# Balanced expert layer: its norm, transposes and router products moved into the loop before it

**Profiler page.** How to read it: one execution, slowest core, us unless ns; L and a number is a source line. 1 busy time by engine, 2 the same in 40 slices (tenths; PEclk the granted TensorE clock), 3 DMA queues, 4 the chain that set the end, 5 groups by cost and what they waited for, 6 DMA issues and landing times. The chain is left out here.

```text
span 1156.4 us, 25326 instructions; the slowest of 8 cores (1139.4 to 1156.4 us)
## 1 busy us (share of the span) xinstructions
PE 884.0 (76%) x10092; PEld 738.2 (64%) x10092; DVE 726.1 (63%) x1995; ACT 430.3 (37%) x1032; POOL 282.4 (24%) x310
## 2 busy tenths in 40 slices
PE   5579968379993877878877999977596788955448
PEld 2346758269992565656655799956465778935437
DVE  4648865623432899957996499857656952137753
ACT  2346862124441234432212644423158733230012
POOL 1333442032204844430001144412302510000000
PEclk9778999569997988988986999978698977975559
DMA  6250002631212650000000000000000043000000
GB/s 145 80 171 3 3 3 78 218 50 49 52 26 53 170 186 3 3 1 1 1 1 0 2 2 1 2 1 0 1 1 1 1 148 125 1 2 4 4 1 7
DMA packets 23236, 46.26 MB, mean 40 GB/s; under 512 B 10558, under 2 KB 17904, under 8 KB 22320
## 3 DMA queue, kind: packets, MB, share of 16 engines
q1 hardware_dynamic: 21248, 40.05, 11.6%
q0 software_dynamic: 1872, 4.59, 2.1%
HBM read 39.29 MB, written 5.34 MB: 39 GB/s over the span
## 5 line engine op out<-in xcount | busy, mean ns | idle before, releaser
L653 ACT ACTIVATE f_hidden<-psum,f_slot_w 128x128 f32<-128x128 f32 x138 | 38.3, 376 | 35.9 <-PE psum L612 33.0
L623 PE MATMUL psum<-f_slot_w,f_hidden 128*128 128x192 f32 x276 | 51.0, 335 | 0.7 <-issue 0.7
L679 DVE TENSOR_TENSOR f_y<-psum,f0b_w 128x192 f32<-128x192 f32 x23 | 8.2, 357 | 65.4 <-PE psum L623 65.4
L623 PEld LDWEIGHTS psum<-f_slot_w,f_hidden 128*128 128x128 f32 x276 | 44.2, 190 | 3.6 <-issue 0.9
L580 POOL DMA_INDIRECT f_x_sorted<-normed_x,f_holder x23 | 24.3, 1055 | 86.5 <-PE psum L599 51.6
L857 DVE BATCH_NORM_STATS2 bn_stats<-residual 128x6 f32<-128x192 f32 x100 | 35.9, 360 | 11.8 <-POOL residual L1149 8.8
L348 PE MATMUL psum<-f_xt,f_w 128*128 128x256 f32 x168 | 42.6, 404 | 0.5 <-PEq L1047 0.5
L2876 PE MATMUL psum<-a_w,a_weighed_t 128*128 128x192 f32 x160 | 32.1, 353 | 13.9 <-ACT a_weighed_t L2928 13.9
L1767 POOL TENSOR_TENSOR a_ku<-a_kernel,a_u_scale 128x768 f32<-128x768 f32 x1 | 1.5, 1478 | 160.2 <-DVE a_top L1743 160.2
L1389 PE MATMUL psum<-f_xt,f_wqk 128*128 128x128 f32 (+1 forms) x256 | 37.4, 297 | 3.9 <-DVE f_probs_blocks L1507 3.9
L1198 PE MATMUL psum<-a_w,a_xt 128*128 128x384 f32 (+1 forms) x128 | 39.5, 457 | 0.9 <-DVE a_by_sin L1310 0.9
(11 more groups left out here) (523 smaller groups left out, 2568.9 us busy)
## 6 DMA issues: line engine op xcount, KB each, us to landing
f0b_w<-in_f0b_w SPq DMA_DIRECT2D x1, 5376.0 KB, 19.9
f0a_w<-in_f0a_w SPq DMA_DIRECT2D x1, 4632.0 KB, 17.7
f_w<-in_f_w SPq DMA_DIRECT2D x1, 4096.0 KB
tok_x<-in_tok_x SPq DMA_DIRECT2D x4, 896.0 KB, 13.4
f2late_w<-in_f2late_w SPq DMA_DIRECT2D x1, 3072.0 KB, 13.2
routed_y<-f_y SPq DMA_DIRECT2D x23, 96.0 KB, 1.6
normed_x<-f_xn SPq DMA_DIRECT2D x16, 96.0 KB, 1.7
f_w<-in_f_w SPq DMA_DIRECT2D x1, 1280.0 KB, 18.3
```

The source lines that it names most:

```text
L623: last = pe.matmul(ps[:, Y_BANK, 0:D], hid[:, s % 2, f * P:(f + 1) * P], w2s[:, s % RING, f, :], start=(f == 0), stop=(f == NF - 1))
L653: act.activation(hid[:, s % 2, f * P:(f + 1) * P], ps[:, HIDDEN_BANK + f, 0:P], ACT.Gelu, bias=own1[:, s % RING, SLOT_W1 - NF + f:SLOT_W1 ...
```

**Timings so far.**

| what | value |
|---|---|
| median of 3 runs | 1163.54 us (1158.86 to 1189.75) |
| the profiled execution, its own time | 1158.36 us |
| its span in the profile (core 1) | 1156.4 us |
| spans of the 8 cores | 1139.4 to 1156.4 us |
| busy, share of the span: PE / PEld / DVE / ACT / POOL | 76% / 64% / 63% / 37% / 24% |

**Computes.**

```python
# end of the first part: x is normalised over E, then
x = gelu(x * eg + ebt)
y = einsum('bnkE,kDE->bnkD', x, ew2) + eb2
h = h + h2 + einsum('bnkD,bnk->bnD', y, rg)
# second part, on flat = layernorm(h)
logits = flat @ router_w.T
probs = softmax(logits, axis=-1)
topk_probs, topk_idx = top_k(probs, 2)
importance = probs.sum(axis=0)
running = 1 + (1 - 0.9) * (importance - 1) + 0.01
balanced = topk_probs / running[topk_idx]
balanced = balanced / balanced.sum(axis=-1, keepdims=True)
outs = einsum('tei,ehi->teh', silu(einsum('th,eih->tei', flat, w1)), w2)
h = h + (outs at topk_idx * balanced).sum(axis=1)
```

**Change tried.**

`route_tiles` is no longer used for this layer (it stays for the last one). `OwnExpertTiles` does its work for each tile inside the second loop of `routed_experts`: GpSimd adds epsilon to the variance, raises it to the power -0.5 and normalises the tile, three iterations behind `weigh`; TensorE transposes it four behind and makes the router products five behind; ScalarE copies the transposed tile out of PSUM; VectorE takes all scores once at the end. The own tiles' transposes and the scores have their buffers from earlier on. The load of the second expert weights (`f2late`) is issued at the start of the block of `routed_experts`, and those of the last layer in the block of `experts`.

```diff
--- before.py
+++ after.py
@@ -335,6 +335,11 @@
         gate = k.buffer(mem, "gate", [P, 2, N]) if w1_up is not None else None
 
         with nc.Block() as block:
+            @block.sync
+            def _(sp):
+                for other in alongside:
+                    k.fetch(sp, other)
+
             @block.tensor
             def _(pe):
...
@@ -421,17 +426,21 @@
         gate_ready.passed(G * E * NF)
 
 
-def moe(k, tag, E, F, kind, top, func, gated=False, second=None, alongside=()):
+def moe(k, tag, E, F, kind, top, func, gated=False, second=None, ahead=None, alongside=()):
 
 
     w = k.w[tag]
     with ExitStack() as mem:
         sb = lambda name, shape: mem.enter_context(k.nc.sbuf_tensor(f"{tag}_{name}", shape, F32))
-        xt, W = sb("xt", [P, NC, OWN * P]), sb("weights", [P, k.T, E])
-        route_tiles(k, tag, W[:, :, :], xt, alongside)
+        if ahead is None:
+            xt, W = sb("xt", [P, NC, OWN * P]), sb("weights", [P, k.T, E])
+            route_tiles(k, tag, W[:, :, :], xt)
+        else:
+            xt, W = ahead.xt, ahead.W
         chooser = Router(k, W[:, :, :], E, kind, mem, w["lower"], top, bank=7, own=OWN)
         k.T = OWN
-        experts(k, E, F, xt, w["w1"], k.w[second or tag]["w2"], W, func, chooser, second or tag, w1_up=w["up"] if gated else None)
+        experts(k, E, F, xt, w["w1"], k.w[second or tag]["w2"], W, func, chooser, second or tag, w1_up=w["up"] if gated else None,
+                alongside=alongside)
         chooser.finished()
 
@@ -970,6 +979,82 @@
             s.passed(T)
+class OwnExpertTiles:
+
+
+    TURN_BANK, SCORE_BANK = 0, 4
+
+    def __init__(self, k, ctx, E):
+        self.k, self.E = k, E
+        sb = lambda name, shape: ctx.enter_context(k.nc.sbuf_tensor(f"f2_{name}", shape, F32))
+        self.xt, self.W = sb("xt", [P, NC, OWN * P]), sb("weights", [P, T, E])
+
+    def begin(self, mem):
+        k = self.k
+        sb = lambda name, shape: mem.enter_context(k.nc.sbuf_tensor(f"f2_{name}", shape, F32))
+        self.XN, self.XR = sb("xn", [P, 2, D]), sb("x_turned", [P, 2, NC, P])
+        self.minus_half = sb("minus_half", [P, 1])
+        self.ones_ready, self.noted, self.inverse_ready, self.var_ready = k.count("o_ones_ready"), k.count("o_noted"), k.count("o_inverse_ready"), k.count("o_var_ready")
+        self.xn_ready, self.x_turned = k.count("o_xn_ready"), k.count("o_x_turned")
+        self.xt_ready, self.scored = k.count("o_xt_ready"), k.count("o_scored")
+
+    def turned(self, t, rows):
+        return self.xt[0:rows, :, t * P:(t + 1) * P] if t < OWN else self.XR[0:rows, t % 2, :, :]
+
+    def ones(self, dve):
+        dve.memset(self.minus_half[:, :], -0.5)
+        dve.memset(self.xt[C:P, :, :], 1.0)
+        dve.memset(self.XR[C:P, :, :, :], 1.0).then_inc(self.ones_ready.sem, 1)
+
+    def normalise(self, pool, t):
+        k = self.k
+        if t == 0:
+            pool.wait_ge(self.ones_ready.sem, self.ones_ready.after(1))
+        pool.wait_ge(self.noted.sem, self.noted.after(t + 1))
+        pool.tensor_scalar(k.rstd[:, t:t + 1], k.mv[:, t, 1:2], EPS, None, ALU.add).then_inc(self.var_ready.sem, 1)
+        pool.wait_ge(self.var_ready.sem, self.var_ready.after(t + 1))
+        pool.tensor_tensor(k.rstd[:, t:t + 1], k.rstd[:, t:t + 1], self.minus_half[:, :], ALU.pow).then_inc(self.inverse_ready.sem, 1)
+        pool.wait_ge(self.inverse_ready.sem, self.inverse_ready.after(t + 1))
+        if t >= 2:
+            pool.wait_ge(self.x_turned.sem, self.x_turned.after(t - 1))
+        pool.tensor_scalar(self.XN[:, t % 2, :], k.H[:, t, :], k.mv[:, t, 0:1], k.rstd[:, t:t + 1], ALU.subtract, ALU.mult).then_inc(self.xn_ready.sem, 1)
+
+    def turn(self, pe, t):
+        k = self.k
+        pe.wait_ge(self.xn_ready.sem, self.xn_ready.after(t + 1))
+        if t >= 1:
+            pe.wait_ge(self.xt_ready.sem, self.xt_ready.after(t))
+        for c in range(NC):
+            last = pe.transpose(k.ps[0:C, self.TURN_BANK, c * P:(c + 1) * P], self.XN[:, t % 2, c * C:(c + 1) * C], k.ident[:, :])
+        last.then_inc(self.x_turned.sem, 1)
+
+    def spread(self, act, t):
+        act.wait_ge(self.x_turned.sem, self.x_turned.after(t + 1))
+        if t >= OWN + 2:
+            act.wait_ge(self.scored.sem, self.scored.after(t - 1))
+        act.copy(self.turned(t, C), self.k.ps[0:C, self.TURN_BANK, 0:NC * P].rearrange("p (c n) -> p c n", c=NC)).then_inc(self.xt_ready.sem, 1)
+
+    def score(self, pe, t):
+        if t == 0:
+            self.k.arrived(pe, "f2")
+            pe.wait_ge(self.ones_ready.sem, self.ones_ready.after(1))
+        pe.wait_ge(self.xt_ready.sem, self.xt_ready.after(t + 1))
+        E = self.E
+        for c in range(NC):
+            last = pe.matmul(self.k.ps[:, self.SCORE_BANK, E * t:E * t + E], self.turned(t, P)[:, c, :], self.k.w["f2"]["router"][:, c, :],
+                             start=(c == 0), stop=(c == NC - 1))
+        last.then_inc(self.scored.sem, 1)
+
+    def keep(self, dve):
+        dve.wait_ge(self.scored.sem, self.scored.after(T))
+        dve.tensor_copy(self.W[:, :, :].rearrange("p t e -> p (t e)"), self.k.ps[:, self.SCORE_BANK, 0:T * self.E])
+
+    def finished(self):
+        self.ones_ready.passed(1)
+        for s in (self.noted, self.var_ready, self.inverse_ready, self.xn_ready, self.x_turned, self.xt_ready, self.scored):
+            s.passed(T)
+
+
 class RoutedTiles:
 
...
@@ -1045,11 +1130,6 @@
         normed = lambda t: xn[:, t % 2, :]
         turned = lambda t, r: xt[0:r, :, t * P:(t + 1) * P] if t < OWN else XR[0:r, t % 2, :, :]
         with nc.Block() as block:
-            @block.sync
-            def _(sp):
-                for other in alongside:
-                    k.fetch(sp, other)
-
             @block.tensor
             def _(pe):
@@ -2258,7 +2338,8 @@
         with ExitStack() as inner:
             reasoning(k, inner, H1, H2, p_tok)
         with ExitStack() as inner:
-            routed_experts(k, inner, H2)
+            then.begin(inner)
+            routed_experts(k, inner, H2, then)
 
 
@@ -2836,6 +2917,10 @@
     turned_bank = lambda t: (1, 5)[t % 2]
     y_bank = lambda t: (3, 7)[t % 2]
     with nc.Block() as block:
+        @block.sync
+        def _(sp):
+            k.fetch(sp, "f2late")
+
         @block.tensor
         def _(pe):
@@ -2880,7 +2965,7 @@
             in_stages(k, (0, turn), (1, first))
 
             pe.wait_ge(kept.sem, kept.after(T))
-            in_stages(k, (0, turn_weighed), (1, second))
+            in_stages(k, (0, turn_weighed), (1, second), (4, lambda t: then.turn(pe, t)), (5, lambda t: then.score(pe, t)))
 
         @block.scalar
         def _(act):
@@ -2945,12 +3030,15 @@
             centre(3)
             exps(1)
             centre(4)
-            for t in range(T):
-                spread_weighed(t)
+            for t in range(T + 4):
+                if t < T:
+                    spread_weighed(t)
                 if t + 5 < T:
                     centre(t + 5)
                 if t + len(AHEAD) < T:
                     gelu(t + len(AHEAD))
+                if t >= 4:
+                    then.spread(act, t - 4)
 
         @block.vector
@@ -2998,9 +3086,10 @@
                 h = k.H[:, t, :]
                 dve.tensor_tensor(h, h, ps[:, y_bank(t), 0:D], ALU.add).then_inc(y_added.sem, 1)
                 dve.wait_ge(y_added.sem, y_added.after(t + 1))
-                note_stats(k, dve, [t])
+                note_stats(k, dve, [t]).then_inc(then.noted.sem, 1)
 
             dve.memset(HT[C:P, :, :, :], 1.0).then_inc(ones_ready.sem, 1)
+            then.ones(dve)
             k.dve.start()
             for t in range(T):
                 last = note(t)
@@ -3021,12 +3110,13 @@
                     normalise(t + len(AHEAD) + 1)
                 add(t)
             k.dve.end()
+            then.keep(dve)
 
         @block.gpsimd
         def _(pool):
             pool.memset(G[:, :, W1:], 0.0).then_inc(cleared.sem, 1)
             pool.wait_ge(cleared.sem, cleared.after(1))
-            for t in range(T):
+            def weigh(t):
                 if t % HALF == 0:
                     pool.wait_ge(rg_ready.sem, rg_ready.after(t // HALF + 1))
                 pool.wait_ge(gelu_ready.sem, gelu_ready.after(t + 1))
@@ -3036,6 +3126,9 @@
                 pool.tensor_copy(G[:, t % 2, W1:W1 + KE], rg[:, t, :])
                 pool.tensor_tensor(by_expert(G[:, t % 2, 0:W1]), by_expert(X[:, t, :]), rg[:, t, :].unsqueeze(2).broadcast_to([P, KE, D]),
                                    ALU.mult).then_inc(weighed.sem, 1)
+
+            in_stages(k, (0, weigh), (3, lambda t: then.normalise(pool, t)))
+    then.finished()
     ones_ready.passed(1)
     cleared.passed(1)
@@ -3079,6 +3172,8 @@
             k.release()
         k.weights(ctx, "f2", ("router", "w1", "lower"))
         k.weights(ctx, "f1", ("wvg", "wqk", "wo", "conv", "mask", "pos", "wg2", "bg2", "lower"))
+        own = OwnExpertTiles(k, ctx, 8)
```

(14 more changed lines are left out.)

**Outcome.** About level: a run takes 0.37% less time than it did.

The kernel takes 1156.49 us (median of 20 runs, 1151.16 the lowest) against 1161.99 us before (20 runs); the ratio is 0.9963, with a 95% interval of 0.9945 to 0.9981. The ratio and its interval compare the fast runs alone, while the medians also hold a few runs that fell into a slower state of the chip. By the ratio it is 4.3 us less of some 1161, between 2.2 and 6.4 us. 9.7 us had been forecast.

What follows compares the result with a forecast made beforehand. VectorE was taken to bound the loop, with a 3.28 us period. The terms -22.2 + 4 + 1.5 + 7 summed to -9.7 us; the prediction was 1153 us from 1163.5, range 1144 to 1164.

Steps and rivals of the forecast that it cites:

- What goes: Behind the loop, the whole stage from the last statistics to the copied scores goes: 22.2 us, all on the path.
- The tail: Behind the loop, the last tile's tiny steps, norm, transposes and copies to the scores come back: about 4 us.
- TensorE's extra work: On the last tiles, where TensorE has no idle time left, extra transposes and products cost 1 to 2 us.
- The step that failed: In the VectorE-bound loop, GpSimd's norm runs into VectorE's next product, 0.6 us in each of about 12 iterations: 7 us.
- Taking turns: In the loop, VectorE and GpSimd alternate: VectorE's product takes 0.72 us alone, its equal-sized sum 1.73 us beside GpSimd's weighing.
- The slower side: Loop period grows 1.7 us or more over 13 iterations, 22 us, ending at 1169 us; slower by over 2%: 0.03.

**Why the prediction was right in direction and wrong in size.**

**The main cause.** The change takes a stage of 22.2 us from behind the loop and leaves 4.9 us of it there, but it makes GpSimd the bound of the loop in VectorE's place: an iteration takes 4.20 us instead of 3.28, and the loop ends 10.8 us later. The gain within this stretch is 22.16 - 4.93 - 10.81 = 6.4 us; the whole kernel shows 4.3 us, with an interval of 2.2 to 6.4 us. Nearly all of the 10.8 us hangs on two steps on one column each, the variance plus epsilon and its power. Without them it took 45.7 us from the first addition to the residual to the end of the last statistics, instead of 55.3 (44.5 before the change). The kernel then took 1150.0 us, 0.9894 of before with an interval of 0.981 to 0.9979; this overlaps the changed kernel's interval (0.9945 to 0.9981), so the cause rests on the times within the loop.

The forecast was a gain of 9.7 us: 22.2 us gone, 4 us of tail, 1.5 us of extra work on TensorE and 7 us on GpSimd's account. It was given as 1153 us from a median of 1163.5 us, which is 10.5 us. Of the 5.4 us between 9.7 and 4.3, the terms below explain 9.7 - 6.4 = 3.3; the other 2.1 us, from 6.4 to 4.3, lie within the interval of the whole time.

**What goes.** The stage behind the loop, all of it on the path, 22.2 us: right. It was read from two rows of the trace before. That nothing waited for the weights that are now loaded earlier fits too: what follows the scores' copy takes 196.0 us before and 195.3 us after, in the mean of the eight cores.

**The tail.** 4 us were forecast for what stays behind the loop, 4.9 us measured. The norm (1.02 us) and the stretch from the copy out of PSUM to the copied scores (1.8 us, forecast 1.9) were sized right. The small part was off: the two tiny steps and the transposes were put at 1 us together, and this part takes 2.1 us. GpSimd starts on the last tile 0.4 us after its statistics, as it is still at the tile before; the two steps with their gaps take 1.0 us (0.23 + 0.57 of their own), and the transposes end 0.7 us behind the norm.

**TensorE's extra work.** 1 to 2 us were forecast for the last tiles. With transposes, products and copies out of the loop, the loop's end came only 0.7 us earlier. With the two tiny steps left out, and all of TensorE's extra work in, it came 1.2 us later than before the change (45.7 against 44.5), but this also holds what GpSimd's norm costs. So the term was set somewhat high for the changed kernel.

**The step that failed** is the one on GpSimd's share of the loop: "the norm comes behind two dependent steps, so I expect it to run into the next product, for some 0.6 us in each of about 12 iterations: 7 us". It priced what the norm would take from VectorE, and kept VectorE as the bound. In the full loop the norm costs VectorE nothing: without the two tiny steps it takes 1.50 us, half a microsecond of it waiting, and the period is 3.29 us, as before the change. What costs is the pair of tiny steps, which had no price of its own within the loop. They have 0.23 and 0.57 us of their own and wait another 0.50 and 0.48 us, since each starts while VectorE is in a product of two SBUF tensors. With the products cut to one column both waits were gone and the period was 3.22 us. Added up, GpSimd's five steps in the changed kernel are 0.18 + 1.15 + 0.73 + 1.05 + 1.02 = 4.13 us, and the gaps make it 4.20: more than VectorE's 3.28.

The prediction never added up GpSimd's own queue. The trace of the kernel before had the rows for it (core 1):

```profile
904.31 0.79 POOL L3036 COPY a_weighed<-a_rg 128x3 f32<-128x3 f32 x1 [1.39 <-ACT a_x L2921]
904.33 0.73 DVE L2993 TENSOR_TENSOR a_x<-a_x,a_eg 128x576 f32<-128x576 f32 x1
...
930.59 0.18 POOL L3036 COPY a_weighed<-a_rg 128x3 f32<-128x3 f32 x1 [1.39 <-ACT a_x L2921]
```

GpSimd had 1.39 us of idle time in an iteration, 1.0 of it needed for the norm, which left 0.4 us for two steps of unknown size. That tiny steps stretch was to be seen as well: this copy of three columns took 0.79 us beside VectorE's product by `eg` and 0.18 us after the last one. The loop's cost became 10.8 us, where 7 + 1.5 had been set. That the two are not further apart is luck, since the 7 us were reckoned for a mechanism that the runs do not show.

**Taking turns.** That VectorE's products and GpSimd's operations exclude each other was read rightly, from one direction: VectorE's sum with `ebt` takes 1.73 us beside GpSimd's weighing (before) and 0.76 us without it (after). The other direction decided. The Trainium skill, SBUF — State Buffer, section "SBUF: two separate sides", calls the port pair that the two share an "exclusive lock", "not a bandwidth split": the first to start has it for its whole instruction, and a VectorE operation with two SBUF inputs takes part in this against a GpSimd operation that reads SBUF. By that rule a step on one column waits as long as a large one. The trace agrees: the variance step of 0.23 us takes 0.73, the power of 0.57 us takes 1.05, and without these two the norm of 1.02 us takes 1.50, each of them about 0.5 us more.

**The slower side.** The rival named for a slower kernel was a power slow on GpSimd, or a norm paid in full by VectorE, 1.7 us for each iteration. Its first part came true in half its size: the power and the step before it, with their waits, lengthen an iteration by 0.9 us. A second power, whose own duration is 0.57 us, was enough to make the kernel slower than before (1164.9 us, 1.0048 with 1.0009 to 1.0088).

**What stays open.** The stretch gained 6.4 us on every core of the profiled execution, at the edge of the interval of the whole time (2.2 to 6.4 us). What follows shows no loss: from the copy of the scores to the end it is 196.0 us before and 195.3 us after in the mean of the eight cores. The first additions came at 889.7 us before and 893.5 us after in that mean, 3.8 us later. Three other kernels whose program is that of the changed kernel up to there (without the two tiny steps, with the power twice, and without the transposes in the loop) had 887.8, 887.8 and 889.0 us. So the later start looks like scatter between executions and not like a cost of the change. Why the whole time shows 4.3 us and not 6.4 is not shown.

**What to carry to other kernels.**

Before work is moved onto an engine with idle time, add up that engine's whole queue for one iteration, tiny steps and the waits between them included, and compare it with the period. Here 3.28 - 0.18 - 1.15 = 1.95 us were free, and the new steps take 0.23 + 0.57 + 1.02 = 1.82 us, which leaves no room for 1.0 us of waits; the share of busy time over the kernel, 24%, does not tell that. On GpSimd beside a VectorE that multiplies two SBUF tensors, count each small step with the rest of the VectorE operation it may meet. The smallest steps can cost more than the large one: leaving two of them out gave 9.6 us back. Whether doing them elsewhere or for several tiles at once would do so was not tried. Then look at which engine the others wait for in one iteration, not at the slices.

**What the runs showed of the hardware that was not expected.**

- A GpSimd step on one column (128x1) takes 0.23 us (adding a constant) or 0.57 us (a power), and 0.73 and 1.05 us when it meets VectorE's product of 576 columns from SBUF; with those products cut to one column it is 0.23 and 0.57 us in all 16 iterations.
- GpSimd's norm of 128x192 with two scalars per partition takes 1.02 us, where VectorE's norm of the same tile took 0.38 us in the removed stage. It is more than half as much again as its addition of two tensors of the same size in an earlier layer (0.58 us), and almost as much as the weighing of 128x576 (1.15 us). The Trainium skill, GPSIMD Engine Reference, section 4.1 "Engine selection", calls one-input operations on GpSimd "roughly line-rate" and those with two inputs about twice as slow as on VectorE. The trace differs: the operation with one tensor input is 2.7 times as slow as VectorE's, and slower per element than GpSimd's with two.
- The removed stage ran at a lower clock than the loop: the windows of each, before (from:to, length, busy time and count of each engine, granted clock, DMA share, GB/s):

```profile
895.00:930.00 35.00, 28.23 (x178) 25.97 (x177) 32.86 (x53) 25.68 (x50) 19.92 (x22) 0.99 0.00 1
938.00:960.00 22.00, 18.96 (x96) 18.33 (x96) 7.64 (x21) 7.39 (x18) 0.00 (x0) 0.55 0.89 284
```

  TensorE, which had been idle for 3.8 us before the stage's first transposes, was granted 0.55 of its 2.4 GHz in the stage, near the lower level of 1.2 GHz, against 0.99 in the loop. Its work was dearer there: four router products span 0.86 us in the stage and 0.51 us in the loop of the changed kernel.
